# Rotary scores in array halves, and an output projection of three float32r products

**Profile.** How to read it: one execution, slowest core, us unless ns; L and a number is a source line. 1 busy time by engine, 2 the same in 40 slices (tenths; PEclk the granted TensorE clock), 3 DMA queues, 4 the chain that set the end, 5 groups by cost and what they waited for, 6 DMA issues and landing times. The chain is left out here.

```text
span 1662.2 us, 37630 instructions
## 1 busy us (share of the span) xinstructions
PE 1580.3 (95%) x12800; PEld 1360.3 (82%) x12800; DVE 1220.5 (73%) x2092; ACT 1012.6 (61%) x1889; POOL 1015.4 (61%) x1108
## 2 busy tenths in 40 slices
PE   5999999689999997999999699999999999999997
PEld 4787777567777776999999688888888888888886
DVE  6999999489999966444444587777777777777764
ACT  4999999399999975434434244444444444444443
POOL 4888988478988973444444245555555555555554
PEclk8999999799999988999999899999999999999999
DMA  9000000000000000000000000000000000000000
GB/s 337 14 1 0 0 0 1 7 20 17 13 16 16 14 4 1 1 1 0 0 0 2 13 10 11 11 13 14 10 13 13 13 13 9 13 13 10 11 7 17
DMA packets 24178, 28.12 MB, mean 17 GB/s; under 512 B 2342, under 2 KB 22950, under 8 KB 23846
## 3 DMA queue, kind: packets, MB, share of 16 engines
q1 hardware_dynamic: 24102, 27.11, 5.0%
HBM read 22.91 MB, written 4.19 MB: 16 GB/s over the span
## 5 line engine op out<-in xcount | busy, mean ns | idle before, releaser
L1146 POOL TENSOR_TENSOR rot_roped<-rot_r 128x512 f32<-128x512 f32 x128 | 164.3, 1284 | 225.3 <-DVE rot_r L1069 225.3
L303 POOL TENSOR_TENSOR a_y<-a_e,a_rows 128x1024 f32<-128x1024 f32 x128 | 240.0, 1896 | 9.1 <-POOL a_rows L297 5.0
L1163 POOL TENSOR_TENSOR rot_e<-rot_e,rot_rows 128x512 f32<-128x512 f32 x128 | 131.6, 1040 | 97.2 <-DVE rot_rows L1042 97.2
L225 DVE TENSOR_REDUCE a_mx<-bank 128x4 f32<-128x512 f32 x256 | 163.4, 676 | 17.0 <-PE bank L502 16.5
L288 POOL TENSOR_TENSOR a_half<-a_e 128x512 f32<-128x512 f32 x128 | 163.2, 1293 | 20.2 <-ACT a_e L395 20.0
L513 PE MATMUL bank<-cst,a_y 128*128 128x128 f32 x1024 | 168.7, 290 | 3.6 <-POOL a_y L303 3.1
L235 DVE TENSOR_TENSOR a_e<-bank,a_mx 128x512 f32<-128x512 f32 x256 | 165.6, 668 | 0.0
L387 ACT ACTIVATE a_pT<-bank 128x512 uint8<-128x512 f32 x256 | 146.9, 604 | 18.7 <-PE bank L513 15.8
L513 PEld LDWEIGHTS bank<-cst,a_y 128*128 128x128 f32 x1024 | 115.9, 144 | 51.3 <-issue 41.2
L73 PE MATMUL bank<-ff_h_high,ff_w_high 128*128 128x256 f32 x512 | 146.6, 286 | 6.4 <-DVE ff_h_low L669 6.4
L395 ACT ACTIVATE a_e<-a_e,a_sc 128x1024 f32<-128x1024 f32 x128 | 147.9, 1156 | 3.3 <-DVE a_e L235 3.2
(11 more groups left out here) (144 smaller groups left out, 4543.3 us busy)
## 6 DMA issues: line engine op xcount, KB each, us to landing
a_cT<-in_ctxT SPq DMA_DIRECT2D x32, 128.0 KB, 2.0
rot_cT<-in_ctxT SPq DMA_DIRECT2D x32, 128.0 KB, 2.0
out<-rot_fin SPq DMA_DIRECT2D x32, 128.0 KB, 1.7
xs<-in_x SPq DMA_DIRECT2D x1, 3200.0 KB, 17.1
ff_w<-in_ff_w SPq DMA_DIRECT2D x1, 2048.0 KB, 11.7
ff_w<-in_ff_w SPq DMA_DIRECT2D x1, 1024.0 KB, 13.9
Wq<-in_Wq SPq DMA_DIRECT2D x1, 1024.0 KB, 15.8
Wk<-in_Wk SPq DMA_DIRECT2D x1, 1024.0 KB, 11.2
```

The lines of the kernel that those rows point to most:

```text
L225: dve.tensor_reduce(mx[p][:, 4 * g:4 * g + 4], bank_s[g % 2][:, :].rearrange("q (h k) -> q h k", h=4), AX.X, ALU.max).then_inc(max_ready, 1)
L303: pool.tensor_tensor(y[p][:, hs, :], e[p][:, hs, :], rows[p][:, 2, hs, None].to_broadcast([P, 8, P]), ALU.mult).then_inc(y_ready, 1)
L1146: pool.tensor_tensor(roped[p][:, n % 2, half * BANK:(half + 1) * BANK], r1[n % 2][:, :], r2[n % 2][:, :], ALU.add).then_inc(rope_ready, 1)
L1163: pool.tensor_tensor(e[p][:, hs, :], e[p][:, hs, :], rows[p][:, 1, hs, None].to_broadcast([P, 4, P]), ALU.mult).then_inc(y_ready, 1)
```

**Timings so far.**

- time, median of 3: 1664.09 us (1663.41 to 1664.29)
- the profiled execution: its time, its span: 1663.97 us, 1662.2 us
- granted TensorE clock, mean: 0.976

**Task.**

```python
q = (decoder_query @ Wq).reshape(B, Sq, H, Dh)          # H = 16, Dh = 64, 128 tokens
k = (encoder_key_value @ Wk).reshape(B, Skv, H, Dh)
v = (encoder_key_value @ Wv).reshape(B, Skv, H, Dh)
q = rope(q).transpose(0, 2, 1, 3) * (1.0 / jnp.sqrt(Dh))
k = rope(k).transpose(0, 2, 1, 3)
v = v.transpose(0, 2, 1, 3)
scores = jnp.einsum('bhqd,bhkd->bhqk', q, k)
scores = jnp.where(mask[:, None, None, :], scores, -1000000000.0)
attn = jax.nn.softmax(scores, axis=-1)
out = jnp.einsum('bhqk,bhkd->bqhd', attn, v).reshape(B, Sq, H * Dh)
x = decoder_query + out @ Wo                             # Wo: 1024 x 256
y = (x - mean) * rsqrt(var + 0.001) * ln_gamma + ln_beta
```

**Patch.** Scores: `scores(n)` now forms eight heads into both banks; a product contracts over 64 partitions, the even head over partitions 0 to 63 into one bank, the odd head over 64 to 127 into the other, in turns. The turned k is written once. Output projection: `Wo` is split into high and low float32r parts in `split_weights`, ScalarE writes the high part of the turned output, VectorE the low part (`low_out`), and the product is three float32r products for each of the eight pieces. Mask: the bytes of an item are loaded onto all 128 partitions, three steps ahead, and ScalarE (no longer VectorE) turns them into the mask rows, with the large numbers at the first partitions of each half. The steps of all engines are put in another order, and the waits on the transpose banks count the float32r reads apart.

```diff
-        pieces = [(w, part, k) for w, part in zip(weights, parts) for k in range(KD)]
+        pieces = [(w, part, k) for w, part in zip(weights, parts) for k in range(w.shape[1])]
...
 # VectorE
-                def mask_rows():
-                    b, p = t - 1, (r - 1) % 2
...
-                        dve.tensor_scalar(maskrow[p][0:3, :], maskrow_u8[p][:, :], 1.0, neg3[:, 0:1], ALU.subtract,
-                                          ALU.mult).then_inc(mask_row_ready, 1)
...
+                def low_out(i):
+                    b = t - S_AV
+                    if live(b):
+                        dve.wait_ge(o_high, 2 * b + i + 1)
+                        if i == 0:
+                            wait_from(dve, proj_done, b)
+                        dve.tensor_tensor(oTs[1][:, 4 * i:4 * i + 4, :].rearrange("c m t -> c (m t)"),
+                                          bank_t[i][:, :],
+                                          oTs[0][:, 4 * i:4 * i + 4, :].rearrange("c m t -> c (m t)"),
+                                          ALU.subtract).then_inc(o_low, 1)
...
+                denominators()
+                row_max(0)
+                row_max(1)
                 copy_x()
-                denominators()
+                subtract(0)
+                subtract(1)
                 rope(0)
                 high_context()
-                mask_rows()
-                row_max(0)
                 tables()
-                subtract(0)
                 rope(1)
-                row_max(1)
-                subtract(1)
+                row_max(2)
                 residual()
-                row_max(2)
+                row_max(3)
                 subtract(2)
+                subtract(3)
+                low_x()
                 rope(2)
-                row_max(3)
-                low_x()
-                subtract(3)
+                low_out(0)
+                low_out(1)
                 rope(3)
...
 # ScalarE
+                def mask_rows():
...
+                        act.activation(maskrow[p][:, :], mask_bytes[m][:, :], ACT.Identity,
+                                       bias=neg[:, 1:2], scale=neg[:, 0:1]).then_inc(mask_row_ready, 1)
...
-                            act.activation(kT[p][:, 0, pieces, :].rearrange("c m t -> c (m t)"), bank[:, :],
-                                           ACT.Copy, scale=low).then_inc(k_odd, 1)
-                            act.activation(kT[p][:, 1, pieces, :].rearrange("c m t -> c (m t)"), bank[:, :],
-                                           ACT.Copy, scale=high).then_inc(t_read, 1)
+                        turned = (qT, kT)[i % 2][p]
+                        act.activation(turned[:, pieces, :].rearrange("c m t -> c (m t)"), bank[:, :],
+                                       ACT.Copy).then_inc(t_read, 1)
...
 # TensorE
-                def scores(g):
+                def scores(n):
...
-                    wait_from(pe, sub_ready, 4 * b + g - 1)
-                    pe.matmul(bank_s[g % 2][:, :], ones[:, :],
-                              maskrow[p][:, None, :].to_broadcast([P, 4, P]), start=True, stop=False)
-                    for n in range(4):
-                        h = 4 * g + n
-                        mm = pe.matmul(bank_s[g % 2][:, n * P:(n + 1) * P], qT[p][:, h // 2, :],
-                                       kT[p][:, h % 2, h // 2, :], start=False, stop=(n == 3))
+                    wait_from(pe, sub_ready, 4 * b + 2 * n)
+                    rows = [slice(HW * u, HW * (u + 1)) for u in range(2)]
+                    for u in range(2):
+                        pe.matmul(bank_s[u][:, :], ones[rows[u], :],
+                                  maskrow[p][rows[u], None, :].to_broadcast([HW, 4, P]), start=True, stop=False)
+                    for i in range(4):
+                        for u in range(2):
+                            mm = pe.matmul(bank_s[u][:, i * P:(i + 1) * P], qT[p][rows[u], 4 * n + i, :],
+                                           kT[p][rows[u], 4 * n + i, :], start=False, stop=(i == 3))
                     mm.then_inc(scores_done, 1)
...
-                            mm = pe.matmul(bank_x[:, D:2 * D], oT[:, k, :], wo[:, k, :], start=(k == 0),
-                                           stop=(k == KE - 1))
+                            mm = split_products(pe, bank_x[:, D:2 * D], [x[:, k, :] for x in oTs],
+                                                [x[:, k, :] for x in wo], start=(k == 0), stop=(k == KE - 1))
...
+                project_qk(0)
                 turn_bank("qk", 0)
-                project_qk(0)
-                turn_bank("qk", 1)
                 scores(0)
                 project_qk(1)
+                turn_bank("qk", 1)
                 turn_bank("qk", 2)
+                project_v(0)
+                turn_bank("qk", 3)
+                turn_bank("p", 0)
                 scores(1)
-                turn_bank("qk", 3)
+                turn_bank("p", 1)
                 project_qk(2)
-                project_v(0)
-                turn_bank("p", 0)
-                scores(2)
-                turn_bank("p", 1)
                 turn_x()
-                project_qk(3)
                 turn_bank("p", 2)
                 turn_bank("p", 3)
-                scores(3)
                 project_v(1)
                 turn_bank("o", 0)
                 turn_bank("o", 1)
+                project_qk(3)
                 project_output(0)
                 project_output(1)
```

More of the change, by code:

```diff
@@ L36 @@
 NCONST = 392
-ROWS = dict(a1_bo=0, a2_bo=1, ff_b2=2, gamma=3, beta=4)
+ROWS = dict(a1_bo=0, a2_bo=1, ff_b2=2)
+LAST_ROWS = dict(gamma=0, beta=1)
 def wait_from(eng, sem, count):
@@ L324, in add_bias @@
                         if isinstance(b, int) and b == 0:
-                            pool.wait_ge(sh.rows_in, 16)
+                            pool.wait_ge(sh.rows_in, 32)
                         pool.tensor_tensor(x_of(b), x_of(b), row[:, bias, :], ALU.add).then_inc(biased, 1)
@@ L852, in rotary_attention @@
     with stack:
-        xs, ident, cst, row = sh.xs, sh.ident, sh.cst, sh.row
+        xs, ident, cst, row = sh.xs, sh.ident, sh.cst, sh.last_row
         KE = E // P
@@ L856, in rotary_attention @@
         mask_u8 = sb("mask_u8", [P, B], U8)
-        maskrow_u8 = [sb(f"maskrow_u8_{i}", [3, P], U8) for i in range(2)]
+        mask_bytes = [sb(f"mask_bytes{i}", [P, P], U8) for i in range(4)]
         mcol = sb("mcol", [P, B])
-        neg3 = sb("neg3", [3, 1])
+        neg = sb("neg", [P, 2])
         maskrow = [sb(f"maskrow{i}", [P, P], BF16) for i in range(2)]
@@ L873, in rotary_attention @@
         qT = [sb(f"qT{i}", [P, KE, P]) for i in range(2)]
-        kT = [sb(f"kT{i}", [P, 2, KE, P]) for i in range(2)]
+        kT = [sb(f"kT{i}", [P, KE, P]) for i in range(2)]
         v = [sb(f"v{i}", [P, E]) for i in range(4)]
@@ L879, in rotary_attention @@
         rows = [sb(f"rows{i}", [P, 2, H]) for i in range(2)]
-        oT = sb("oT", [P, KE, P])
+        oTs = [sb(f"oT_{n}", [P, KE, P], F32R) for n in PARTS]
         z = [sb(f"z{i}", [P, D]) for i in range(2)]
@@ L892, in rotary_attention @@
         mask_in = sem("mask_in")
-        mask_cast = sem("mask_cast")
+        bytes_in = [sem(f"bytes_in{i}") for i in range(4)]
         setup = sem("setup")
@@ L897, in rotary_attention @@
         xT_done = sem("xT_done")
-        mask_row_in = [sem(f"mask_row_in{i}") for i in range(2)]
         mask_row_ready = sem("mask_row_ready")
@@ L912, in rotary_attention @@
         t_read = sem("t_read")
-        k_odd = sem("k_odd")
         scores_done = sem("scores_done")
@@ L919, in rotary_attention @@
         y_ready = sem("y_ready")
+        o_high = sem("o_high")
+        o_low = sem("o_low")
         proj_done = sem("proj_done")
@@ L954, in filled, with read, done_by @@
             return turned(t) + (bank_order(t).index(use) + 1)
+        def read(t, use=None):
+            done = len(QK) * done_by(t, S_TR) + len(PR) * done_by(t, S_AV)
+            return done if use is None else done + bank_order(t).index(use) + 1
+        def done_by(t, k):
+            return min(max(t - k, 0), B) if isinstance(t, int) else t - k
         def pair_count(b, r, parity):
@@ L966, in _ @@
             sp.dma_start(mask_u8[:, :], maskT_dram).then_inc(mask_in, 16)
-            sp.dma_start(neg3[:, :], neg_dram).then_inc(mask_in, 16)
+            sp.dma_start(neg[:, :], neg_dram).then_inc(mask_in, 16)
             def step(t, r):
@@ L974, in step @@
                                  ctx_dram[bass.ds(b * P, P), :]).then_inc(ctx_in[r % 2], 16)
-                b = t
+                b = t + 3
                 if live(b):
-                    wait_from(sp, mask_row_ready, b - 1)
-                    sp.dma_start(maskrow_u8[r % 2][:, :], maskrow_dram[bass.ds(b * 3, 3), :]).then_inc(
-                        mask_row_in[r % 2], 16)
+                    wait_from(sp, mask_row_ready, b - 3)
+                    sp.dma_start(mask_bytes[(r + 3) % 4][:, :],
```

(106 more changed lines are left out.)

**After the run.** New time over old: 0.9591, so faster.

The changed kernel took 1596.01 us (median of 4, 1595.54 to 1596.06) against 1664.16 us before: a ratio of 0.9591, 95% interval 0.9574 to 0.9607, 68 us less. The profiled execution has a span of 1594.2 us, against 1662.2.

What follows compares the result with a forecast made beforehand. TensorE was taken to bound the rotary stage; 2.0 us from scores and 0.8 from the projection, less 0.5 of waits, gave 2.3 us a step, times 32 is 74, less 4 for Wo: 70 us, so 1594 us, range 1572 to 1642.

Steps and rivals of the forecast that it cites:

- Scores: about half of 4.4 us goes, 2.0 after some loss: Rotary stage, score products: two 64-row halves side by side save 2.0 us of the 4.4 us a step.
- column halves, seen in the product with the values: 16 half-width products at 0.119 us apiece, against 0.22 us for a score product, taken as sign that array halves overlap.
- The loss at a change of shape: Rotary stage, TensorE: some loss at each change of shape, already taken off in the 2.0 us saved on scores.
- Projection: 24 float32r products at 0.118 us, 0.8 saved: Output projection: 24 float32r products at the feed-forward's 0.118 us take 2.8 us against 3.64, 0.8 us saved.
- Waits in the new order give back about 0.5 us a step: Rotary step: with VectorE at 88% of the step, waits in the new order lose about 0.5 us of the saving.
- The saving counts 32 times: Rotary stage: the step repeats every 22.1 us, so TensorE's saving in a step counts some 32 times, until another engine binds.
- Splitting Wo adds some 4 us once: Output projection weights: splitting Wo adds some 4 us, once, taken off the 74 us saved.
- VectorE trades a mask row for two low parts, 17 us a step stay: VectorE, rotary step: loses a 1.40 us mask row, gains two 0.68 us low parts; 17 us stay against TensorE's some 19.3.
- The strongest way to slower, the low part's way over ScalarE and VectorE holding up the projection: Output projection: held up 1.2 us a step, with halves running in turn; 1681 us, chance of slower 0.06.

**Why the prediction was right, and where its terms were off.**

The forecast was 1594 us with a range of 1572 to 1642; measured were 1596.01. The main cause of the 68 us is TensorE's own time in the rotary stage, which bounded the kernel before and after (busy 100 of 100 us, full clock, in both): the two halves of the score products run side by side, and the output projection takes less. A step of the stage fell from 22.10 to 19.65 us, and 27 full steps make 65 of the 68. With both undone and all else kept the kernel took 1661.56 us, against 1662.69 for the kernel before on that chip. The halves are the larger part: the same products issued half after half cost 45 us, though even then the halves overlap in part; with one plain float32 product for each piece of the projection the kernel took 21.6 us more. Ahead of the stage 2.4 us of the 68 arose where the programs are the same; they can't be put down to the change.

*Scores: about half of 4.4 us goes, 2.0 after some loss.* Right in mechanism, a little high: 1.84 us (4.26 to 2.42). The prediction took column halves, seen in the product with the values, as a sign for row halves; that was an inference, and the run with the halves in turn (1.89 us a group in place of 1.21) shows it to hold. The page "TensorEngine Tiling (Array Packing)" of the Trainium skill, section "Tiling Modes", says that tiles can load weights and multiply in parallel; by that rule the loads of both halves overlap too, and the trace agrees: the sixteen weight loads of eight products span 1.08 us, as the eight loads of four full-height products did, and the eight products take 0.99 us, where those four took 0.89.

*The loss at a change of shape.* It is there, at the transposes: four of them ahead of a score group take 0.53 us, elsewhere 0.43, and 0.43 ahead of a score group in the kernel before. The transposes of a step rose by 0.25 us, two such groups making 0.2 of it. With it, the scores gave 1.6 us a step and not 2.0. The same page of the Trainium skill, same section, says that a change of tiling mode drains the engine. The trace agrees, with some 0.1 us each time.

*Projection: 24 float32r products at 0.118 us, 0.8 saved.* Measured 2.73 / 24 = 0.114 us each, 0.91 saved. Reading the rate from the feed-forward stage of the same trace was sound.

*Waits in the new order give back about 0.5 us a step.* This term was wrong: TensorE waited for nothing between 1000 and 1500 us; all its waits of the stage lie at the start and the end. So the step fell by 2.41 us on average, not by 2.3.

*The saving counts 32 times.* Only 27 steps are full; 27 x 2.41 is the 65 us found, and filling and draining gave 4 more. The larger step and the smaller count nearly cancelled: that the sum came within 2 us is luck.

*Splitting Wo adds some 4 us once.* The forecast gave no row for it. TensorE's wait at the start of the stage grew by 3.2, from 11.6 to 14.8 us; with the split of Wo left out of the changed kernel it was 12.1, so the split itself takes 2.7.

*VectorE trades a mask row for two low parts, 17 us a step stay.* True as a sum (84.22% of 19.65 us is 16.5 us) but too rough as a reason. In that place the trade was needed: with the mask row made by VectorE in the middle of its step the kernel took 1632.38 us, more than half of the gain lost, though VectorE was busy only 88.38 of 100 us. Two microseconds of that engine's idle time a step lie ahead of the first row maximum; between the scores and the residual, which frees a bank for TensorE, there was about 1 us of room for 2.1 us of longer passes, and TensorE waited for the residual in every step, up to 1.3 us. With the same work moved into VectorE's idle time the kernel took 1600.79 us.

*The strongest way to slower, the low part's way over ScalarE and VectorE holding up the projection.* Not seen in the full steps: the projection of k between the values' product and the output projection (1403.56 to 1405.07 us) covers it. It cost 1.1 us in two waits over the whole stage.

**What to carry to other kernels.**

Where TensorE never waits, sum its time for one step from the starts of the groups, before and after, and multiply by the full steps only; filling and draining have waits of their own. Contractions over 64 partitions paid here in pairs, with neighbours in the issue order on opposite halves (each half had its own bank; one bank for both was not run). When the bounding engine gets faster, don't judge the next engine by its busy share: find the wait in its list, and put extra work there, not into the chain that frees the bounding engine's buffers.

**What the runs showed of the hardware that was not expected.**

The same VectorE pass, 128x128 mask bytes to bf16 with two scalar operands, took 0.26 to 0.35 us after the denominators, and 1.38 to 1.39 in every full step when it stood in the middle, where a GpSimd pass of 1.27 us is recorded 0.03 us after it and ends within 0.1 us of it. The table pass of the changed kernel meets GpSimd in the same way, and shows that one engine waits for the other. Two steps of it:

```profile
1434.68 0.28 DVE L1048 TENSOR_SCALAR rot_tabk<-cst,rot_mcol 128x128 f32<-128x128 f32 x1
1434.71 1.38 POOL L1156 TENSOR_TENSOR rot_roped<-rot_r 128x512 f32<-128x512 f32 x1 [2.91 <-DVE rot_r L1066]
...
1473.97 1.38 DVE L1048 TENSOR_SCALAR rot_tabk<-cst,rot_mcol 128x128 f32<-128x128 f32 x1
1474.00 1.27 POOL L1156 TENSOR_TENSOR rot_roped<-rot_r 128x512 f32<-128x512 f32 x1 [2.91 <-DVE rot_r L1066]
```

In 25 steps VectorE's pass takes 0.28 or 0.29 us and GpSimd's 1.38 or 1.39; in 6 VectorE's takes 1.38 or 1.39 and GpSimd's 1.27 or 1.28. The recorded starts, 0.03 us apart both times, do not tell which of the two will wait. Where GpSimd's pass came 0.16 and 0.23 us later, in the last two steps of the kernel before, the mask row took 0.19 and 0.27 us, and not the 1.40 of its other steps. So a busy time read from a row can be mostly waiting.

The page "SBUF — State Buffer" of the Trainium skill, section "Who interferes with whom", says that a VectorE pass of this kind can contend with GpSimd for a shared pair of ports, and that the one that issues first keeps the pair for its whole instruction while the other is blocked. The pairs of times agree with it.
